# The query of a grouped attention comes out transposed: weights stationary, normalised input moving

**Profiler page.** One profiled execution on the slowest core, in us unless ns is written; L12 is line 12 of the kernel. 1 busy time (PEld: TensorE's weight loads), 2 busy tenths in 40 slices (PEclk: granted clock), 3 DMA queues, 4 the chain that ended last, 5 costly groups with the idle time before them and its releaser, 6 DMA issues.

```text
span 391.1 us, 7257 instructions; the slowest of 8 cores (388.0 to 391.1 us)
## 1 busy us (share of the span) xinstructions
PE 371.1 (95%) x2055; PEld 317.4 (81%) x2055; DVE 284.6 (73%) x433; ACT 229.8 (59%) x389; POOL 264.1 (68%) x203
## 2 busy tenths in 40 slices
PE   0899999999999999999999999999999999989986
PEld 0899698868988898978988888887988889858772
DVE  1676669866886459876887459876898379989852
ACT  2466547952876418853776519754676538868610
POOL 0204807787579937798489837799397938999901
PEclk9999999999999999999999999999999999999999
DMA  6953021023400051012300052012300030080000
GB/s 171 315 203 109 28 107 28 1 55 109 134 2 2 2 214 28 1 55 108 115 22 2 0 175 69 3 54 71 146 28 2 1 109 2 7 292 1 3 0 28
DMA packets 7207, 27.38 MB, mean 70 GB/s; under 512 B 1152, under 2 KB 2176, under 8 KB 4992
## 3 DMA queue, kind: packets, MB, share of 16 engines
q1 hardware_dynamic: 7168, 26.92, 20.7%
HBM read 26.65 MB, written 0.26 MB: 69 GB/s over the span
## 4 chain that ended last, share of the span: by engine, by line
PE 86%; DVE 4%; issue 3%; ACT 3%; DMA 2%; SPq 1%; POOL 0%; DVEq 0%; ACTq 0%; POOLq 0%
PE psum L1197 28%; PE psum L1198 26%; PE psum L1199 26%; PE psum L1246 4%; DMA x_in<-in_x 2%; DVE running_max L828 1%; PE psum L1529 1%; ACT pT_hi L550 1%; ACT scoresT L511 1%; ACT scoresT L534 1%; SPq L301 0%; POOL pT_lo L389 0%; PE psum L1524 0%; DVE v_lo L816 0%; DVE acc L889 0%
## 5 line engine op out<-in xcount | busy, mean ns | idle before, releaser
L389 POOL TENSOR_TENSOR pT_lo<-scoresT,pT_hi 128x512 fp32r<-128x512 f32 (+1 forms) x104 | 132.4, 1298 | 60.7 <-ACT pT_hi L550 60.6
L511 ACT ACTIVATE scoresT<-psum 128x512 f32<-128x512 f32 (+1 forms) x104 | 60.7, 596 | 33.7 <-PE psum L1199 23.7
L828 DVE TENSOR_TENSOR running_max<-psum,running_max 128x512 f32<-128x512 f32 (+1 forms) x88 | 60.4, 687 | 23.2 <-ACT scoresT L511 19.2
L550 ACT ACTIVATE pT_hi<-scoresT 128x512 fp32r<-128x512 f32 (+1 forms) x104 | 62.1, 625 | 10.2 <-PE psum L1199 8.6
L840 DVE TENSOR_TENSOR scoresT<-scoresT,psum 128x1024 f32<-128x1024 f32 (+1 forms) x64 | 62.0, 1011 | 6.7 <-PE psum L1246 6.7
L856 DVE TENSOR_TENSOR psum<-psum,scoresT 128x512 f32<-128x512 f32 x88 | 61.1, 694 | 5.0 <-DVE psum L856 0.5
L534 ACT ACTIVATE scoresT<-scoresT 128x1024 f32<-128x1024 f32 (+1 forms) x64 | 56.5, 895 | 9.6 <-DVE scoresT L840 9.3
L1197 PE MATMUL psum<-wv_hi,ctx_lo 128*128 128x256 f32 (+1 forms) x208 | 59.5, 286 | 0.5 <-DVE wv_lo L927 0.5
L1199 PE MATMUL psum<-wv_hi,ctx_hi 128*128 128x256 f32 (+1 forms) x208 | 58.8, 283 | 0.0
L1198 PE MATMUL psum<-wv_lo,ctx_hi 128*128 128x256 f32 (+1 forms) x208 | 58.8, 283 | 0.0
L1197 PE MATMUL psum<-ctx_hi,wk_lo 128*128 128x384 f32 (+1 forms) x128 | 46.9, 367 | 10.7 <-DVE ctx_lo L788 10.3
(11 more groups left out here) (142 smaller groups left out, 709.1 us busy)
## 6 DMA issues: line engine op xcount, KB each, us to landing
wq_raw<-in_Wq SPq DMA_DIRECT2D x8, 1024.0 KB, 5.2
wo_raw<-in_Wo SPq DMA_DIRECT2D x7, 1024.0 KB, 5.2
wk_raw<-in_Wk SPq DMA_DIRECT2D x8, 256.0 KB, 2.6
wv_raw<-in_Wv SPq DMA_DIRECT2D x4, 512.0 KB, 3.6
ctx_raw<-in_ctxT SPq DMA_DIRECT2D x4, 384.0 KB, 10.6
last_wo_raw<-in_Wo SPq DMA_DIRECT2D x1, 1024.0 KB, 7.0
WbT<-in_WbT SPq DMA_DIRECT2D x1, 1024.0 KB, 9.2
ctx_raw<-in_ctxT SPq DMA_DIRECT2D x2, 449.0 KB, 13.1
```

The source lines that it names most:

```text
L389: pool.tensor_tensor(lo[0:n, :], sT[0:n, kt, :], f32(hi[0:n, :]), ALU.subtract)\
L511: act.activation(sT[0:n, kt, :], bank(kt % S_RING)[0:n, :], ACT.Copy).then_inc(s_ev, 1)
L550: act.activation(p_slot(g, kt)[0][0:n, :], sT[0:n, kt, :], ACT.Copy).then_inc(p_hi_s, 1)
L828: dve.tensor_tensor(rmax[0:n, :], bank(kt % S_RING)[0:n, :], so_far, ALU.max).then_inc(mx_s, 1)
```

**Old kernel.**

| | before |
| --- | --- |
| time, median of three runs | 392.1 us (391.48 to 392.15) |
| the profiled execution: its time / span of its slowest core | 392.68 us / 391.1 us |
| spans of the eight cores | 388.0 to 391.1 us |
| TensorE matmuls busy | 371.1 us, 95% (2055 matmul records) |
| VectorE / ScalarE / GpSimd busy | 284.6 / 229.8 / 264.1 us |
| clock granted to TensorE, mean | 1.00 on every core |

**Task.**

```python
def attention(query, kv, Wq, bq, Wkv, bkv, Wo, bo):   # 32 heads of 128, 8 key groups of 4 heads
    q = (query @ Wq + bq).reshape(B, L, 8, 4, 128)
    k_, v_ = split(kv @ Wkv + bkv, 2)                 # 8 groups of 128 each
    scores = einsum('blkgd,bmkd->bkglm', q, k) * scale
    o = einsum('bkglm,bmkd->blkgd', softmax(scores), v).reshape(B, L, 4096)
    return o @ Wo + bo
x, ctx: shapes (4, 256, 512) and (4, 1601, 512), all float32
x = x + tanh(g_xattn) * attention(layernorm(x), ctx, ...)
x = x + tanh(g_ffn) * experts(layernorm(x), ...)      # a dense layer and the two best of 8 low-rank experts
```

**Modification.** The query's weights become the stationary operand, one head of 128 columns at a time, and the transposed input of 128 tokens moves. The result lies with the head dimension on the partitions. Per group there are 16 calls of `product` (four heads by four chunks), 48 matmuls of 128 columns, where there were 12 of 512; the copy to `q_nat`, the four transposes and two semaphores go. The bias addition waits for the products. Besides, all engines' lists are put in another order: in the prologue the first value weights are split ahead of the key weights, the function table is loaded late and value tiles 6 and 7 follow the scores; within the groups queries, keys, scores, values and the softmax steps are interleaved anew. The diff is cut to the query, the prologue and the start of the groups.

```diff
     vh = [sb("v_hi", [P, KT, 2 * HD], F32R), sb("v_lo", [P, KT, 2 * HD], F32R)]
-    q_nat = sb("q_nat", [P, GQ * HD])
     qh = [sb("q_hi", [P, GQ, TOK], F32R), sb("q_lo", [P, GQ, TOK], F32R)]
...
-    q_mm, q_cp, qx_mm = sem("q_multiplied"), sem("q_copied"), sem("q_transposed")
+    q_mm = sem("q_multiplied")
     q_b, q_hi_s, q_split = sem("q_with_bias"), sem("q_hi_ready"), sem("q_split")
...
-        def q_copy(g):
-            act.wait_ge(q_mm, g + 1)
-            need(act, qx_mm, g)
-            act.activation(q_nat[:, :], bank(B_Q), ACT.Copy).then_inc(q_cp, 1)
...
-        load_function_table()
+        first_wv_hi(0)
         first_wk_hi()
-        for i in range(0, 2):
+        first_wv_hi(1)
+        for i in range(0, 4):
             ctx_hi(*CTX_UNITS[i])
-        first_wv_hi(0)
-        for i in range(2, 4):
-            ctx_hi(*CTX_UNITS[i])
-        first_wv_hi(1)
+        v_hi(0, 0)
         for i in range(4, 6):
             ctx_hi(*CTX_UNITS[i])
-        v_hi(0, 0)
+        for i in range(0, 4):
+            first_wq_hi(i)
         k_hi(0, 0)
         x_hi()
-        for i in range(0, 3):
-            first_wq_hi(i)
-        ctx_hi(*CTX_UNITS[6])
-        first_wq_hi(3)
-        ctx_hi(*CTX_UNITS[7])
         k_hi(0, 1)
         v_hi(0, 1)
-        q_copy(0)
-        ctx_hi(*CTX_UNITS[8])
+        for i in range(6, 8):
+            ctx_hi(*CTX_UNITS[i])
         tanh_gates()
+        v_hi(0, 2)
         q_hi(0)
-        v_hi(0, 2)
+        for i in range(8, 10):
+            ctx_hi(*CTX_UNITS[i])
         k_hi(0, 2)
-        ctx_hi(*CTX_UNITS[9])
         for kt in range(0, 4):
             evict(0, kt)
         k_hi(0, 3)
-        for kt in range(4, 12):
+        for kt in range(4, 10):
+            evict(0, kt)
+        load_function_table()
+        for kt in range(10, 13):
             evict(0, kt)
         v_hi(0, 3)
-        evict(0, 12)
...
         def q_bias(g):
-            dve.wait_ge(qx_mm, g + 1)
+            dve.wait_ge(q_mm, g + 1)
             if g == 0:
                 dve.wait_ge(bq_rdy, 1)
...
+        first_wv_lo(0)
         first_wk_lo()
+        first_wv_lo(1)
         for i in range(0, 4):
             ctx_lo(*CTX_UNITS[i])
         x_stats()
         x_mean_var()
         x_var_eps()
-        for i in range(0, 2):
-            first_wv_lo(i)
         x_normalised()
+        v_lo(0, 0)
         for i in range(4, 6):
             ctx_lo(*CTX_UNITS[i])
-        v_lo(0, 0)
-        first_wq_lo(0)
+        for i in range(0, 2):
+            first_wq_lo(i)
         x_lo()
-        for i in range(1, 4):
+        for i in range(2, 4):
             first_wq_lo(i)
         for i in range(6, 8):
             ctx_lo(*CTX_UNITS[i])
-        k_lo(0, 0)
-        v_lo(0, 1)
-        k_lo(0, 1)
+        for c in range(0, 2):
+            k_lo(0, c)
         q_bias(0)
         gated_residual()
         q_lo(0)
         for i in range(8, 10):
             ctx_lo(*CTX_UNITS[i])
-        for kt in range(1, 4):
+        for kt in range(1, 3):
             running_max(0, kt)
+        for u in range(1, 3):
+            v_lo(0, u)
         k_lo(0, 2)
-        for kt in range(4, 6):
+        running_max(0, 3)
+        k_lo(0, 3)
+        for kt in range(4, 13):
             running_max(0, kt)
-        k_lo(0, 3)
-        for kt in range(6, 13):
-            running_max(0, kt)
-        for u in range(2, 4):
-            v_lo(0, u)
+        v_lo(0, 3)
...
         def query(g):
-            for k in range(DC):
-                if g == 0:
-                    pe.wait_ge(wq0_split, k + 1)
-                    pe.wait_ge(xT_lo_s, 1)
-                elif k % 2 == 0:
-                    pe.wait_ge(wq_split, 2 * g - 1 + k // 2)
-                    if k == 0:
-                        need(pe, o_split, g - 1)
-                product(bank(B_Q), [a[:, k, :] for a in xT], [w[:, k, :] for w in wq],
-                        k == 0, k == DC - 1, q_mm if k == DC - 1 else None)
+
+            for h in range(GQ):
+                for k in range(DC):
+                    if h == 0 and g == 0:
+                        pe.wait_ge(wq0_split, k + 1)
+                        pe.wait_ge(xT_lo_s, 1)
+                    elif h == 0 and k % 2 == 0:
+                        pe.wait_ge(wq_split, 2 * g - 1 + k // 2)
+                        if k == 0:
+                            need(pe, o_split, g - 1)
+                    product(bank(B_Q)[:, h * TOK:(h + 1) * TOK], [w[:, k, h * HD:(h + 1) * HD] for w in wq],
+                            [a[:, k, :] for a in xT],
+                            k == 0, k == DC - 1, q_mm if (h, k) == (GQ - 1, DC - 1) else None)
 
         def transposes(pairs, done):
             for n, (o, source) in enumerate(pairs):
                 ins = nc.tensor.transpose(o, source, ident[:, :])
                 if n == len(pairs) - 1:
                     ins.then_inc(done, 1)
-
-        def query_transposes(g):
-            pe.wait_ge(q_cp, g + 1)
-            transposes([(bank(B_Q)[:, h * TOK:(h + 1) * TOK], q_nat[:, h * HD:(h + 1) * HD])
-                        for h in range(GQ)], qx_mm)
...
         keys(0, 0)
-        for kt in range(0, 2):
+        for kt in range(0, 3):
             value_tile(0, kt)
         x_transposes()
-        for kt in range(2, 5):
+        keys(0, 1)
+        for kt in range(3, 6):
             value_tile(0, kt)
-        keys(0, 1)
         query(0)
-        value_tile(0, 5)
-        query_transposes(0)
         keys(0, 2)
-        value_tile(0, 6)
         for kt in range(0, 4):
             scores(0, kt)
         keys(0, 3)
-        for kt in range(4, 11):
+        for kt in range(4, 13):
             scores(0, kt)
-        value_tile(0, 7)
-        for kt in range(11, 13):
-            scores(0, kt)
+        for kt in range(6, 8):
+            value_tile(0, kt)
 
         for g in range(KVH - 2):
             if g % 2 == 0:
+                max_transposes(g)
                 query(g + 1)
-                max_transposes(g)
-                keys(g + 1, 0)
                 max_spread(g)
-                keys(g + 1, 1)
-                query_transposes(g + 1)
-                for c in range(2, 4):
+                for c in range(0, 4):
                     keys(g + 1, c)
...
```

More of the change, by code:

```diff
@@ L421, in _ @@
                 split_wo(g, 0)
-                for kt in range(0, 3):
+                for kt in range(0, 4):
+                    p_lo(g, kt)
+                split_wk(g + 2)
+                for kt in range(4, 13):
                     p_lo(g, kt)
                 split_wo(g, 1)
-                for kt in range(3, 13):
+                for i in range(0, 2):
+                    split_wq(g + 2, i)
+                split_wv(g // 2 + 1)
+            else:
+                p_lo(g, 0)
+                split_wo(g, 0)
+                for kt in range(1, 13):
                     p_lo(g, kt)
                 split_wq(g + 2, 0)
+                split_wo(g, 1)
+                split_wq(g + 2, 1)
                 split_wk(g + 2)
[L429 to L440, removed]
-                for i in range(0, 2):
-                    split_wq(g + 2, i)
-        g = KVH - 2
-        for kt in range(0, 2):
[L446 to L451, removed]
+        g = KVH - 2
+        for i in range(0, 2):
+            split_wo(g, i)
+        for kt in range(0, 13):
             p_lo(g, kt)
@@ L607, in _ @@
         k_hi(0, 3)
-        for kt in range(4, 12):
+        for kt in range(4, 10):
+            evict(0, kt)
+        load_function_table()
+        for kt in range(10, 13):
             evict(0, kt)
         v_hi(0, 3)
-        evict(0, 12)
         for g in range(KVH - 2):
             if g % 2 == 0:
+                q_hi(g + 1)
+                exp(g, 0)
                 k_hi(g + 1, 0)
-                q_copy(g + 1)
-                for b in range(0, 2):
-                    exp(g, b)
                 p_hi(g, 0)
-                k_hi(g + 1, 1)
-                q_hi(g + 1)
-                k_hi(g + 1, 2)
+                exp(g, 1)
+                for c in range(1, 4):
+                    k_hi(g + 1, c)
                 exp(g, 2)
@@ L625, in _ @@
                     p_hi(g, kt)
-                k_hi(g + 1, 3)
-                exp(g, 3)
+                for b in range(3, 5):
+                    exp(g, b)
+                evict(g + 1, 0)
+                exp(g, 5)
                 p_hi(g, 4)
-                exp(g, 4)
+                for kt in range(1, 4):
+                    evict(g + 1, kt)
                 p_hi(g, 5)
+                exp(g, 6)
+                p_hi(g, 6)
+                exp(g, 7)
+                p_hi(g, 7)
                 v_hi((g + 1) // 2, 4)
-                for kt in range(0, 2):
-                    evict(g + 1, kt)
[L634 to L645, removed]
+                p_hi(g, 8)
+                v_hi((g + 1) // 2, 5)
+                evict(g + 1, 4)
+                for kt in range(9, 13):
+                    p_hi(g, kt)
+                for kt in range(5, 7):
```

(327 more changed lines are left out.)

40 lines of the change are left out of this document (2 added, 38 removed).

**Predicted.** TensorE, busy 95% of the span, was taken to bound the kernel. From 392.1 us, plus 18 us for the query, less 2 us given back for the reordering, came about 408 us, range 389 to 414.

**Outcome.** Run time went up by 4.6%.

The changed kernel took 410.3 us (median), the kernel before 391.99 us: ratio 1.0464, 95% interval 1.0445 to 1.0483, or 18.3 us more. The forecast was 408 us in a range of 389 to 414.

A forecast was written before the change was run, and what follows sets the result against it.

The forecast's parts named there:

- main term: Query on TensorE: 48 products with their own weight loads add 2.1 to 2.6 us a group, 17 to 20 us over eight.
- correction: Reordered prologue and waits: 2 us given back for value weights (0.55 us wait), running maximum and slack on the vector engines.
- The load as floor: Query on TensorE: each product of 128 columns brings a weight load with its own floor, 0.11 to 0.12 us apiece.
- the forecast's two grounds: TensorE load pace: two load starts 0.11 us apart behind a pause, and 16 warm-up transposes at 0.109 us apiece.
- main rival: Query on TensorE: load hides behind 128 columns, query keeps 2.8 us, transposes go; 388.5 us, chance of faster 0.19.
- The worse case: Query on TensorE: 128 columns drop to the plain products' pace, 10.3 us a group, about 449 us; no separate chance given.
- Off the bottleneck: ScalarE waits for TensorE, so dropping its eight copies of 0.6 us buys nothing by itself.

**Why the prediction was right in its main term and wrong in its correction.**

**The cause, right.** The change makes the kernel slower because the query's 48 products run at the pace of their weight loads and not of their columns. A query of a group takes 5.31 us where 2.76 us and 0.44 us of transposes stood: 2.11 us more, 16.9 us over eight groups. The kernel before with that change alone took 410.34 us beside 392.07, the complete change 410.3 beside 391.99.

**The load as floor, right.** The forecast took 0.11 to 0.12 us a product for the weight load, from the distance of two loads behind a pause (0.11 us) and the pace of warm-up transposes (0.109 us); measured was 0.111. The runs showed that it is the load: with 64 instead of 128 weight columns the pace fell to 0.060 us and the kernel took 405.39 us beside 405.88 of the kernel before on that chip; with 64 instead of 128 moving columns the pace stayed at 0.11; with 256 it rose only to 0.12 and the kernel took 413.35 us beside 392.07. The two loads are the better of the forecast's two grounds: a load of the transposes lasts 140 ns where one of the query lasts 192, and that both forms still come at the same pace may be chance. The Trainium skill, "TensorE: Matmul & The Clock Gate", section "LDWEIGHTS (loading the stationary operand)", puts a load at its columns divided by 1.2 in ns, whatever the rows of the contraction, which for 128 columns gives an estimate of 107 ns. The traces agree: 0.111 us a product, and loads of 128 columns last 190 ns and of 66 columns 136 ns (on average, value products of the changed kernel), 0.87 ns a column between them. The same page's section "Back-to-back issue gap" gives about 81 ns for sustained products of 128 columns; this kernel's 0.111 us does not agree, and the measurement decides.

**The way to a faster kernel, refuted.** The forecast's main rival had the load hidden behind 128 columns, and 388.5 us. In the trace after, only a query's first product is followed within 0.06 us (28.93 to 28.99 in the first query), as its weights were loaded behind the work ahead of it; from the second one on the load shows. The worse case, 449 us at the pace of the plain products, did not come either.

**Off the bottleneck, right as far as seen.** The forecast expected nothing from the eight copies that ScalarE no longer makes. ScalarE's busy time fell from 229.8 to 225.3 us, TensorE stayed 95% busy, and no gain from the copies shows; they were not put back alone.

**The correction, wrong.** The forecast added 18 us for the query and gave back 2 us for the reordered lists: for the wait of 0.55 us on the value weights, for waits on the running maximum, and for slack on the vector engines. The first two did shrink: TensorE no longer waits for the value weights (a wait that only two of the eight cores of the kernel before show), and its waits for the running maximum fell from 2.8 to 1.6 us. What the forecast left out is the prologue. TensorE's first product starts at 12.10 us instead of 10.31 us: ScalarE loads its function table for 1.28 us at 7.34 us instead of at 1.38 us, and both it and VectorE split three weight parts ahead of the context that this product waits for; which of the two costs how much was not tried apart. TensorE then waits another 0.8 us for the context and 0.5 us for the query's low part. Against the old order with the same query, the prologue loses 3.5 us and the groups win 4.0 us. The net is nothing, where 2 us were given back.

**The sum.** Two errors partly cancel in the 408 us, and that much is luck: the query was put at 18 us and measured 16.9, and the 2 us given back did not come. With both as measured the sum would be 409 us. The remaining 1.4 us of the 18.3 us was not traced; the two profiled executions, 392.68 and 409.92 us, lie only 17.2 us apart.

**What to carry to other kernels.**

In these runs a product costs about the larger of two times, its columns moving and its weights loading: 0.23 us for 512 columns, 0.117 to 0.12 for 256, 0.111 for 128 and 0.11 for 64, with 128 weight columns loaded for each. Turning a product round to save a transpose pays only if the new moving side still hides the load; here twelve loads a group became 48 to save 0.44 us of transposes and a copy off the bottleneck. The floor could be read beforehand, from the distance between two load starts behind a pause: 0.11 us in the kernel before, 0.111 in the query after.

**What the runs showed that was not expected.**

With only 64 instead of 128 columns moving in the query's products, TensorE's records are busy without a gap, and yet the granted clock fell: in one query it was 1.00 from 51.82 to 55.50 us and 0.50 (1.2 GHz) from 56.00 to 58.40 us, and 0.50 behind it from 58.40 to 62.00 us. That kernel took 443.94 us where the kernel before took 405.88 on the same chip. There the queries of the two other kernels with 128 columns moving ran at 1.00 in the stretches looked at, 49.00 to 54.30 us with the query alone changed and 98.99 to 101.87 us with 64 weight columns. With 256 columns moving, on another chip, the mean clock of every core was 0.998 or 1.000. Why the clock fell with 64 columns is not shown. The Trainium skill, "TensorE: Matmul & The Clock Gate", section "What's actually happening", has the clock at 1.2 or 2.4 GHz by how busy the array has lately been; the 0.50 is the lower of these levels, though the records before it are busy without a gap. All three kernels on that chip also dip to 0.81 for several microseconds, which is neither level, and no run here shows the cause.
